# Attention output accumulator: copied to SBUF by ScalarE in place of VectorE, its transposes five entries later

## What was changed

The copy of acc to summed is issued by ScalarE after the exps of steps 0 and 1 of the next chunk (after the last chunk, at once). The entry "output" goes from place 4 to place 9 of the list. VectorE's wait for the last values and its copy are gone; an increment of a semaphore nobody waits for stays there.

```diff
-        LEAD, TURN_LAG, OUT_AT = 25, 5, 4
+        LEAD, TURN_LAG, OUT_AT = 25, 5, 9
...
             for t in range(PARTS):
                 exp_step(0, 0, t)
 
+            def evacuate(n):
+
+                act.wait_ge(pv_done, (n + 1) * KT + 2)
+                nc.scalar.activation(summed[:, :], acc[:, :], ACT.Copy).then_inc(evacuated, 1)
+
             def turn(it, last):
                 for c in range(NCH):
                     n = it * NCH + c
...
                     if not (last and c == NCH - 1):
                         for t in range(PARTS):
                             exp_step((c + 1) % NCH, n + 1, t)
+                    evacuate(n)
...
                     drain(it, c, n, body_entries(c, last), last)
-                    dve.wait_ge(pv_done, (n + 1) * KT + 2)
-                    nc.vector.tensor_copy(summed[:, :], acc[:, :]).then_inc(evacuated, 1)
+                    dve.sem_inc(passed_v, 1)
```

## The computation

```python
Q = (x @ Wq).reshape(B, S, H, dk).transpose(0, 2, 1, 3)
K = (x @ Wk).reshape(B, S, H, dk).transpose(0, 2, 1, 3)
V = (x @ Wv).reshape(B, S, H, dv).transpose(0, 2, 1, 3)
r = _sinusoid_rel_pos(S, dk)
term1 = jnp.einsum('bhqd,bhkd->bhqk', Q, K)
term2 = jnp.einsum('bhqd,kd->bhqk', Q, r)
term3 = jnp.einsum('hd,bhkd->bhk', u, K)[:, :, None, :]
term4 = jnp.einsum('hd,kd->hk', v, r)[None, :, None, :]
scores = (term1 + term3 + _rel_shift(term2 + term4)) / jnp.sqrt(jnp.asarray(dk, dtype=x.dtype))
attn = jax.nn.softmax(scores, axis=-1)
out = jnp.einsum('bhqk,bhkd->bqhd', attn, V).reshape(B, S, H * dv)
return out @ Wo + bo
```

## Where the time went without the edit

| | |
|---|---|
| median of 3 runs | 2657.29 us |
| the profiled execution, its own time | 2653.19 us |
| its span in the profile | 2651.5 us |
| busy TensorE | 2404.7 us (91%) |
| busy VectorE | 2047.8 us (77%) |
| busy ScalarE | 1486.2 us (56%) |
| busy GpSimd | 1061.7 us (40%) |
| copies of acc to summed (L796) | 32, 692 ns each, from 261.1 to 1875.2 us |

### Profiler output for the unedited kernel

How to read it: one execution, slowest core, us unless ns; L and a number is a source line. 1 busy time by engine, 2 the same in 40 slices (tenths; PEclk the granted TensorE clock), 3 DMA queues, 4 the chain that set the end, 5 groups by cost and what they waited for, 6 DMA issues and landing times. The chain is left out here.

```text
span 2651.5 us, 59543 instructions
## 1 busy us (share of the span) xinstructions
PE 2404.7 (91%) x18088; PEld 1268.8 (48%) x18088; DVE 2047.8 (77%) x4524; ACT 1486.2 (56%) x2007; POOL 1061.7 (40%) x1339
## 2 busy tenths in 40 slices
PE   6679999999999999999999999999764999999990
PEld 3314333433343333333333343342454888888890
DVE  6688998998997998999899899994355656555554
ACT  4406665666665666666666666667332444444443
POOL 6703333433353234334433353343347433322274
PEclk9858999999999999999999999999866999999995
DMA  8781222232132123222222232211425222221154
GB/s 270 278 165 40 78 69 64 82 81 70 49 102 83 49 61 112 61 58 72 86 73 68 64 92 72 69 55 44 148 92 172 89 82 84 82 83 35 37 98 133
DMA packets 174500, 238.58 MB, mean 90 GB/s; under 512 B 38488, under 2 KB 139736, under 8 KB 172056
## 3 DMA queue, kind: packets, MB, share of 16 engines
q1 hardware_dynamic: 131224, 122.64, 16.8%
q0 software_dynamic: 28944, 90.01, 10.0%
q10 hardware_dynamic: 14064, 22.55, 2.9%
HBM read 114.77 MB, written 119.95 MB: 89 GB/s over the span
## 5 line engine op out<-in xcount | busy, mean ns | idle before, releaser
L778 DVE TENSOR_REDUCE part<-mx_ps 128x1 f32<-128x512 f32 (+1 forms) x2048 | 1241.2, 651 | 132.9 <-PE mx_ps L550 107.1
L720 ACT ACTIVATE prob<-sc_ps 128x1024 f32<-128x1024 f32 x1024 | 992.3, 1021 | 476.2 <-PE sc_ps L575 277.9
L550 PE MATMUL mx_ps<-kmax,qop 96*128 96x512 f16 (+3 forms) x2400 | 713.5, 350 | 30.6 <-DMA qop<-scratch_qk 26.6
L587 PE MATMUL acc<-prob,vals 128*32 128x512 f32 x4096 | 546.6, 606 | 6.9 <-POOL prob L862 5.9
L834 POOL TENSOR_SCALAR_AFFINE_SELECT prob<-prob 128x256 f32<-128x256 f32 x256 | 103.9, 406 | 985.5 <-ACT prob L720 985.5
L550 PEld LDWEIGHTS mx_ps<-kmax,qop 96*128 96x128 f16 x2400 | 211.0, 98 | 576.0 <-DVE part L778 330.0
L1451 PE MATMUL gu<-xh,half 128*128 128x256 f16 (+1 forms) x3744 | 391.5, 260 | 5.8 <-DVE xh L1559 5.8
L575 PE MATMUL sc_ps<-qop,kexp 97*128 97x512 f16 (+3 forms) x1280 | 360.3, 347 | 4.0 <-ACT joint L720 0.8
L1451 PEld LDWEIGHTS gu<-xh,half 128*128 128x128 f16 x3744 | 329.5, 98 | 43.3 <-issue 8.7
L572 PE MATMUL sc_ps<-qop,kexp 97*128 97x512 f16 (+3 forms) x1152 | 330.0, 350 | 7.2 <-ACT prob L720 6.9
L1577 DVE SCALAR_TENSOR_TENSOR hid<-gu,ball,act_out 128x256 f32<-128x256 f32 (+1 forms) x312 | 140.3, 450 | 218.1 <-ACT act_out L1504 215.0
(11 more groups left out here) (163 smaller groups left out, 2148.2 us busy)
## 6 DMA issues: line engine op xcount, KB each, us to landing
scratch_xs<-zero POOLq DMA_DIRECT2D x69, 528.0 KB, 4.1
scratch_ys<-zero POOLq DMA_DIRECT2D x68, 512.0 KB, 6.3
qop<-scratch_qk SPq DMA_DIRECT2D x480, 64.0 KB, 3.1
scratch_qk<-stg SPq DMA_DIRECT2D x16, 1028.0 KB, 4.3
raw<-in_w ACTq DMA_DIRECT2D x12, 1024.0 KB, 10.9
xin<-scratch_xs SPq DMA_DIRECT2D x41, 256.0 KB, 2.7
scratch_vs<-vst SPq DMA_DIRECT2D x16, 512.0 KB, 4.8
scratch_ys<-yout SPq DMA_DIRECT2D x29, 256.0 KB, 2.2
```

What stands on the lines that cost most here:

```text
L550: last = nc.tensor.matmul(bank[:, col:col + width], q(cls), kmax[0:NSPLIT, h, run[0] * P:run[0] * P + width], start=True, stop=True, skip_ ...
L587: last = nc.tensor.matmul(acc[32 * h:32 * h + 32, :], vals[:, key_block(c, step), h, :], prob[:, (2 * step + h // 2) % NP, h % 2, :], star ...
L720: nc.scalar.activation(into, sc_ps[:, pair, :, :], ACT.Exp, scale=SCALE).then_inc(exped, 1)
L778: nc.vector.reduce_max(into, mx_ps[:, pos % NM, 0:width], AX).then_inc(slot_free, 1)
```

## Expected

VectorE and TensorE, locked together by three mx_ps banks and both nearly full, were taken to bound the attention stage; 24 of 32 boundaries at 0.4 to 0.7 us, 10 to 17 us less 1, gave 2668 us, range 2652 to 2682.

## On the chip

New time over old: 1.0073, so slower.

The kernel takes 2676.44 us after the change (median of 6 runs, 2671.37 to 2681.14) and 2653.8 us before it (6 runs, 2648.19 to 2659.74): a ratio of 1.0073 between the runs of the two kernels, 95% interval 1.0056 to 1.0091, which is slower by about 19 us (15 to 24). The two medians alone lie 22.6 us apart.

A forecast was written before the change was run, and what follows sets the result against it.

The forecast's parts named there:

- VectorE gains next to nothing: At the chunk boundary VectorE would wait for the first maxima tile instead of copying: 0.04 us per chunk, about 1 us saved.
- The forecast's way to the other side: VectorE's total work limits the chunk: 24 times 0.7 us saved, 2640 us; the chance of faster was 0.12.
- The price of the copy on ScalarE: Ahead of the four exps of steps 2 and 3: about 0.64 us, making TensorE's step 3 scores about 0.6 us later.
- The transposes' new place: Five entries later in TensorE's list, right before the values behind the step 3 scores: may add 0.1 us.
- The loop's turns are free: Every fourth chunk, where the loop turns, ScalarE has 2.68 us free before these exps, so the copy costs nothing.

The follow-up runs named there:

- the spare work alone: Kernel before, VectorE still copying, plus one extra 128x512 ScalarE copy between unused SBUF tiles behind the exps of step 1: 2657.75 us, ratio 1.0012.
- the six variants: Follow-ups: transposes at 9 alone; spare ScalarE copy alone, or with 9; ScalarE copying with 6, 11, or a step earlier with 9: 2657.75 to 2674.94 us.

## Afterwards

### Why the prediction was right, and where it was not

The kernel became slower by 0.73%, 2676.44 us; slower was forecast, with 2668 us and a range of 2652 to 2682 us. The forecast sum was 24 boundaries between chunks at 0.4 to 0.7 us each, less 1 us: 9 to 16 us. The boundaries gave 12.0 us; of the loss beyond them the profile shows 5.0 us in the turns of the loop, which the sum put at nothing.

The words used here: a chunk has 18 steps, and in each TensorE computes scores, ScalarE takes their exps, and TensorE multiplies them with the values. A period runs from the first exp of one chunk to that of the next. It is regular (21 of them) where the loop does not turn in it and it belongs neither to the first chunk nor to the last four. The place of the transposes is their position in TensorE's list of 82 entries: 4 before the change, 9 after it.

**Main cause, shown for about 12 of the 19 us.** Two delays of TensorE meet behind each of the regular chunk boundaries. ScalarE's copy stands ahead of four exps that run back to back and makes them start 0.49 us later (4.65 us after the boundary's first exp, 4.16 before); TensorE waits for them before its scores of step 3. And the four transposes of the output, 0.60 us of TensorE in the profile, left step 2, where moving them away frees 0.21 us, for step 3, where nothing hides them. The scores of step 4 come 0.55 us later, and the mean regular period grew from 50.98 to 51.46 us, which is 9.9 us over 21 chunks and 2.1 us more in the last three. With the copy left on VectorE, a spare copy of the same size on ScalarE that nobody waits for, and the transposes at place 9, the period was 51.48 us and the kernel about 16 us slower. So the growth of the period is the time that ScalarE is occupied at that point and the new place, not the copy's arrival. This growth is not the whole loss: with the transposes moved alone the period rose by 0.12 us only, and with ScalarE's copy one step earlier by 0.04 us, and these kernels were still about 8 and 9 us slower than the one before.

**VectorE gains next to nothing: right.** The prediction said that the 0.69 us copy lay in the shadow of TensorE's first maxima tile, and that its removal would save 0.04 us per chunk. After the change VectorE waits 0.90 us there, and its first reduction starts 0.42 us behind that tile's start as before. With VectorE's copy put back, and a spare copy on ScalarE in its stead, the period was 51.48 against 51.46 us. Where ScalarE delayed nothing, VectorE's copy counted for a little more: 51.10 us with it and place 9, 51.03 us with the copy on ScalarE one step earlier and place 9. The forecast's way to the other side, a chunk limited by VectorE's total work, did not occur.

**The price of the copy on ScalarE: right, its effect too large.** About 0.64 us was estimated and 0.60 us measured. The Trainium skill, "ScalarE: Activation LUTs", section "What ACT_TABLE_LOAD costs", gives 186 ns plus 0.833 ns per column for an activation with immediate operands, an estimate of 0.61 us for 512 columns; the trace agrees with 603 ns. The exp behind it starts 0.48 us after the copy's start, not 0.60. The same section says that activations back to back overlap by about 93 ns; here the two rows overlap by 0.12 us, and the measured figure is the one used. The prediction passed 0.6 us on to the scores of step 3. The first of them came 0.46 us later (5.74 against 5.28 us after the boundary's first exp), the last 0.26 us (6.66 against 6.40). Before the change they were not at their earliest: the transposes in step 2 held TensorE up, and with the transposes moved alone these scores started at 6.19 us. Part of the delay by the exps was thus there already.

**The transposes' new place: the term that was mis-sized.** They "may add 0.1 us". Alone they did: the period rose by 0.12 us with that move alone. In the change they add 0.27 us (51.46 against 51.19 us with ScalarE's copy and the transposes at place 6). Moved alone, they free 0.21 us in step 2 and lengthen the way from the scores to the values by 0.33 us; with the exps late, the first part is lost and the second stays. Two errors thus met in the sum: 0.6 and 0.1 were forecast, and on the scores of step 4 it was 0.27 (ScalarE's copy with place 6) and 0.28 more (place 9). That the forecast 0.4 to 0.7 us per boundary held the measured 0.48 us is luck to that extent: one term was too large and the other too small by about as much.

**The loop's turns are free: right for the copy, wrong for the sum.** The forecast said that ScalarE has room before the exps there, and put the turns at nothing; it also counted one turn in four boundaries, eight, where the loop turns six times. The quickest of the six turns took 57.8 us before and after the change, so neither the copy nor the transposes cost anything in a quick turn. But the six together took 357.7 us in the profile after and 352.7 us before, 5.0 us more. What differs is how long TensorE's clock stays at half. Two turns after the change: TensorE's first work behind each, then windows of each, the first slow (60.69 us), the second quick (57.84 us); the columns of a window are its length, the busy times of TensorE, its weight loads, VectorE, ScalarE and GpSimd, then TensorE's granted clock, the DMA share and GB/s:

```profile
1062.09 1.03 PE L580 MATMUL sc_ps<-qop,kexp 97*128 97x128 f16 x8 [3.33 <-issue]
...
1492.38 0.93 PE L580 MATMUL sc_ps<-qop,kexp 97*128 97x128 f16 x7 [3.32 <-issue]
```

```profile
1062.00:1069.40 7.40, 6.37 (x31) 3.62 (x31) 4.31 (x8) 3.54 (x5) 4.92 (x5) 0.50 0.76 232
1069.40:1074.70 5.30, 5.23 (x18) 1.83 (x18) 1.84 (x4) 2.98 (x4) 1.94 (x1) 0.50 0.53 136
...
1492.30:1499.40 7.10, 6.37 (x31) 3.62 (x31) 4.06 (x8) 3.49 (x5) 4.63 (x5) 0.55 0.77 240
1499.40:1505.00 5.60, 5.48 (x38) 2.16 (x38) 4.12 (x10) 4.30 (x6) 2.25 (x1) 1.00 0.41 110
```

In both, TensorE had stood idle while the loop turned (3.33 and 3.32 us with no wait that the profile shows) and the clock then was at half, 1.2 GHz. In the quick turn it was back at 2.4 GHz in the second window, 5.6 us with 38 matmuls; in the slow one it stayed at half there, 5.3 us with 18. The same score pair takes 1.06 us at one level and 0.60 at the other. The Trainium skill, "TensorE: Matmul & The Clock Gate", section "Part 1: The HAM clock gate", names these two levels, 1.2 and 2.4 GHz. Over all runs the mean granted clock was 0.9435 before, 0.9414 with the transposes moved alone, 0.9428 with the spare work alone and 0.9390 after the change. In the 48 turns of the eight profiled executions (six in each; these two kernels and the six variants), the 32 with less than 7 us at half took 57.8 to 59.9 us, the 8 with about 10 us took 59.5 to 61.0, and the 8 with 13 to 14 us took 60.6 to 61.2. Before the change one of six turns had 10 us; after it two had 10 and two had 13 to 14. An estimate of what this can be worth: 0.0045 less clock over 2676 us is 12 us of TensorE's time at full speed, at most, and the 24 periods leave 7 of the 19 us open. Over all kernels tried, what the periods leave of the loss is larger where the clock is lower, up to 10 us at 0.9383. So the clock fits as the source of these 7 us, but that is an argument from how the numbers run together: no run held the clock fixed, and why it returns later after the change is not settled.

**Left open.** Besides the cause of the clock's late return: of the 22.4 us between the two profiled spans, 5.6 us lie outside the attention's periods, 2.2 of them ahead of its first exp, where the kernels do the same, and no run told whether the rest is more than the spread of single executions (the runs of before span 11.6 us).

### What to carry to other kernels

Work moved to an engine that is idle for a third of the time costs what it delays at the place where it lands: the same copy one exp step earlier, in a gap of 0.40 us, left 0.04 of the 0.48 us per period. The regular period is not the kernel, though: that kernel was still 9 us slower than the one before, so look also at the periods in which the loop turns, and at the clock there. Before taking work off a busy engine, look at what it waits for next: if its next input arrives only when the removed work ends, nothing is won. And judge two small moves together, since a wait that hides one of them may be what the other creates or uses up.

### What the runs showed of the hardware

Two activations back to back overlap by 0.12 us in the rows, so a 0.60 us copy delays the next exp by 0.48 us. After the loop's turn, the granted clock returned from half to full about 11 us behind the boundary's first exp at 1487.40 (0.50 over 1497 to 1498 us, 1.00 over 1499 to 1500) and about 18 us behind the one at 1057.10, in the same execution (0.50 over 1074 to 1075 us, 0.81 over 1075 to 1076). The slower turn cost 2.85 us (60.69 against 57.84 us). Such turns occur in the kernel before too: one of its six took 61.01 us.
